# Keys by values in two products instead of three, the features' sum on VectorE, and products kept across stage ends

**Trace summary.** One profiled execution on the slowest core, in us unless ns is written; L12 is line 12 of the kernel. 1 busy time (PEld: TensorE's weight loads), 2 busy tenths in 40 slices (PEclk: granted clock), 3 DMA queues, 4 the chain that ended last, 5 costly groups with the idle time before them and its releaser, 6 DMA issues. The chain is left out here.

```text
span 1473.1 us, 25239 instructions
## 1 busy us (share of the span) xinstructions
PE 1409.8 (96%) x9776; PEld 1338.7 (91%) x9778; DVE 753.0 (51%) x1523; ACT 605.8 (41%) x1334; POOL 311.5 (21%) x349
## 2 busy tenths in 40 slices
PE   6999999999999899999999999859999999999996
PEld 5899999999999899999999999859999999977774
DVE  7687562131413366766766766612231223267787
ACT  3388421121322466766766766511111212214444
POOL 2011000000000337448358356220000000000012
PEclk9999999999999999999999999979999999999999
DMA  9241632232413502212212203666031222473313
GB/s 241 46 100 34 214 108 77 78 107 73 141 56 103 147 8 82 64 33 82 61 36 82 61 18 125 216 174 175 22 97 32 85 70 60 131 224 99 84 57 112
DMA packets 138930, 140.39 MB, mean 95 GB/s; under 512 B 41177, under 2 KB 126083, under 8 KB 138446
## 3 DMA queue, kind: packets, MB, share of 16 engines
q1 hardware_dynamic: 133707, 119.93, 27.7%
q0 software_dynamic: 5120, 19.06, 4.5%
HBM read 94.77 MB, written 44.19 MB: 94 GB/s over the span
## 5 line engine op out<-in xcount | busy, mean ns | idle before, releaser
L1335 ACT ACTIVATE att_feat<-att_ps_z,att_neg_max 125x256 f32<-125x256 f32 x320 | 132.9, 479 | 98.5 <-DVE att_neg_max L1457 52.3
L1457 DVE TENSOR_REDUCE att_neg_max<-att_ps_z 125x2 f32<-125x512 f32 x160 | 103.3, 683 | 55.1 <-PE att_ps_z L1582 54.1
L1278 POOL TENSOR_TENSOR att_k_lo<-att_feat,att_k_hi 125x512 fp32r<-125x512 f32 x80 | 108.4, 1373 | 5.2 <-ACT att_k_hi L1344 2.0
L1933 PE MATMUL sage_ps_a<-late_p,late_adj 125*125 125x256 f32 x400 | 96.5, 281 | 0.0
L1935 PE MATMUL sage_ps_a<-late_p,late_adj 125*125 125x256 f32 x400 | 96.4, 281 | 0.0
L1847 ACT ACTIVATE sage_mean<-sage_ps_a,all_inv_col 125x256 f32<-125x256 f32 x40 | 19.0, 476 | 183.0 <-PE sage_ps_a L1935 183.0
L144 PE MATMUL sage_ps_p<-late_wn_hi,turned_hi 128*125 128x256 f32 x272 | 77.4, 285 | 15.5 <-DVEq L1907 15.5
L144 PE MATMUL sage_ps_s<-late_ws_hi,turned_hi 128*125 128x256 f32 x320 | 90.0, 281 | 1.8 <-DVE sage_mid L1894 1.4
L144 PE MATMUL sage_ps_p<-graph_wide_hi,turned_hi 128*125 128x256 f32 x320 | 89.8, 281 | 0.7 <-PEq L157 0.7
L145 PE MATMUL sage_ps_p<-graph_wide_lo,turned_hi 128*125 128x256 f32 x320 | 89.8, 281 | 0.0
L145 PE MATMUL sage_ps_s<-late_ws_lo,turned_hi 128*125 128x256 f32 x320 | 89.8, 281 | 0.0
(11 more groups left out here) (334 smaller groups left out, 4500.8 us busy)
## 6 DMA issues: line engine op xcount, KB each, us to landing
sage_raw_f<-in_L_ffn_w SPq DMA_DIRECT2D x16, 512.0 KB, 4.1
adj_dram<-graph_adj SPq DMA_DIRECT2D x1, 5468.8 KB
late_adj<-adj_dram POOLq DMA_DIRECT2D x5, 1093.8 KB, 9.1
att_raw_v<-v SPq DMA_DIRECT2D x8, 625.0 KB
oT_hi<-att_att_hi SPq DMA_DIRECT2D x40, 125.0 KB, 1.7
oT_lo<-att_att_lo SPq DMA_DIRECT2D x40, 125.0 KB, 1.9
sage_x_in<-in_x SPq DMA_DIRECT2D x40, 125.0 KB
mid<-sage_mid SPq DMA_DIRECT2D x40, 125.0 KB
```

Source lines behind the costliest of these rows:

```text
L1278: nc.gpsimd.tensor_tensor(k_lo[0:M, t % 2, :], feat[0:M, t % 2, :], k_hi[0:M, t % 2, :].bitcast(F32), ALU.subtract).then_inc(k_ready, 1)
L1335: last = nc.scalar.activation(feat[0:M, t % 2, h * NF:(h + 1) * NF], ps_z[t % 2][0:M, h * NF:(h + 1) * NF], ACT.Exp, bias=neg_max[0:M, t % ...
L1457: nc.vector.tensor_reduce(neg_max[0:M, t % 2, :], ps_z[t % 2][0:M, :].rearrange("p (h f) -> p h f", h=2), AX_X, ALU.max, negate=True).then ...
L1933: pe.matmul(ps_a[t % 2][0:M, 0:PW], adj[0:M, t // 2, a, of(t)], p_hi[a], start=(a == 0), stop=False)
```

**Old kernel.**

| what | before |
|---|---|
| median of 3 runs | 1477.09 us |
| profiled execution, its span | 1474.94 us, 1473.1 us |
| PE, DVE, ACT, POOL busy, share of the span | 96%, 51%, 41%, 21% |
| 500 to 700 us: PE, DVE, ACT, POOL busy | 198.81, 128.95, 133.16, 117.00 of 200 us |
| 700 to 900 us: PE, DVE, ACT, POOL busy | 199.57, 139.61, 138.51, 107.93 of 200 us |
| 900 to 1000 us: PE busy, granted clock | 78.19 of 100 us, 0.90 |
| PE's wait at the start of sage1, attention, tail | 15.5, 4.2, 2.4 us |
| loads of the adjacency by GpSimd, issue to landing | 9.1 us (median of 5, 1093.8 KB each) |

**Computes.**

```python
xn = _layernorm(x)                                   # x: 1250 nodes x 1024
x = x + gnn(xn, src, dst, ...) + mix(xn[None], ...)[0]
x = x + ffn(_layernorm(x)[None], ...)[0]

def mix(x, w_qkv, w_out, b_out, proj):               # 16 heads of 64, 256 features each
    q, k, v = split(x @ w_qkv); ...                  # to heads
    q_prime = exp(z_q - max(z_q)); k_prime = exp(z_k - max(z_k))   # z = einsum('bhtd,hdf->bhtf', ., proj)
    kv = jnp.einsum('bhtf,bhtd->bhfd', k_prime, v)
    k_sum = jnp.sum(k_prime, axis=2)
    z = 1.0 / (jnp.einsum('bhtf,bhf->bht', q_prime, k_sum) + 1e-06)
    out = jnp.einsum('bhtf,bhfd,bht->bhtd', q_prime, kv, z)
    return out.transpose(...).reshape(B, T, DIM) @ w_out + b_out
```

**Patch.** Values' high and low parts stand side by side in one tile of 128 columns and are multiplied by the keys' high part at once; the third product stays. The two halves of the result are added where it is turned: `pick` holds the identity twice, one above the other. The features' sum over nodes is made by VectorE (`add_k`), in a bank of PSUM, and turned by a product with ones. The first product of attention and that of the tail are moved to the end of the stage ahead, in banks that both stages share. Two loads of the adjacency go from GpSimd to SyncE, and `fill` is placed differently in the last pair.

```diff
 # sage0, end
+            pe.wait_ge(next_ready, 1)
+            for k in range(KC):
+                out = ps_p[1][:, 0:WIDTH[0]]
+                pe.matmul(out, next_hi[:, k, :], xT_hi[:, k, cols(0)], start=(k == 0), stop=False)
+                pe.matmul(out, next_hi[:, k, :], xT_lo[:, k, cols(0)], start=False, stop=False)
+                pe.matmul(out, next_lo[:, k, :], xT_hi[:, k, cols(0)], start=False, stop=(k == KC - 1))
 # attention, SyncE
                 for s in (0, 1):
                     store(hp, s)
+            sp.wait_ge(z_done, HP * 2 * NT)
+            for i in range(ADJ_EARLY):
+                spread_dma(sp, adj[:, i, :, :].bitcast(F32), adj_dram[:, :, 2 * i * M:2 * (i + 1) * M], adj_in[i])
             for s in (2, 3, 4):
                 store(HP - 1, s)
 # attention, GpSimd
             for s in (2, 3, 4):
                 split_att(HP - 1, s)
-            pool.wait_ge(z_done, HP * 2 * NT)
-            pool.wait_ge(g_done["q"], HP * CT)
-            for i in range(ADJ_EARLY):
-                spread_dma(pool, adj[:, i, :, :].bitcast(F32), adj_dram[:, :, 2 * i * M:2 * (i + 1) * M], adj_in[i])
 # attention, ScalarE: features()
                     if t < 2:
                         act.wait_ge(q_turned, hp * NT + (t + 1))
+                    else:
+                        act.wait_ge(k_summed, hp * NT + (t - 1))
 # attention, VectorE
+            def add_k(hp, t):
+                dve.wait_ge(feat_ready, hp * (2 * NT) + (t + 3))
+                if t:
+                    dve.wait_ge(k_summed, hp * NT + t)
+                if t == NT - 1 and hp:
+                    dve.wait_ge(kv_turned, hp)
+                to = k_sum if t == NT - 1 else ps_t[0]
+                if t == 0:
+                    nc.vector.tensor_copy(to[0:M, :], feat[0:M, 0, :]).then_inc(k_summed, 1)
+                else:
+                    nc.vector.tensor_tensor(to[0:M, :], ps_t[0][0:M, :], feat[0:M, t % 2, :], ALU.add).then_inc(k_summed, 1)
...
                     if hp and s < 3:
                         invert(hp - 1, 2 + s)
+                    add_k(hp, 2 * s)
                     if s in KEEP:
                         keep("q", hp, KEEP[s])
+                    add_k(hp, 2 * s + 1)
 # attention, TensorE: add_kv()
-                for n, (l, r) in enumerate(((v_hi, k_hi), (v_lo, k_hi), (v_hi, k_lo))):
-                    if n == 2:
-                        pe.wait_ge(k_ready, hp * NT + (t + 3))
-                    for h in range(2):
-                        at = slice(h * NF, (h + 1) * NF)
-                        last = pe.matmul(ps_kv[0:VW, at], l[0:M, t, h, :], r[0:M, t % 2, at],
-                                         start=(t == 0 and h == 0 and n == 0), stop=(t == NT - 1 and n == 2),
-                                         skip_group_check=True)
+                for h in range(2):
+                    at = slice(h * NF, (h + 1) * NF)
+                    pe.matmul(ps_kv[:, at], v[0:M, t, h, :], k_hi[0:M, t % 2, at], start=(t == 0 and h == 0),
+                              stop=(t == NT - 1), skip_group_check=True)
+                pe.wait_ge(k_ready, hp * NT + (t + 3))
+                for h in range(2):
+                    at = slice(h * NF, (h + 1) * NF)
+                    last = pe.matmul(ps_kv[0:HD, at], v[0:M, t, h, 0:HD], k_lo[0:M, t % 2, at], start=False,
+                                     stop=(t == NT - 1), skip_group_check=True)
 # attention, TensorE: turn_kv()
+                pe.wait_ge(k_summed, (hp + 1) * NT)
...
                 for f in range(4):
-                    last = pe.transpose(ps_o[:, f * VW:(f + 1) * VW], kvT[:, f * P:(f + 1) * P], ident[0:VW, 0:VW])
+                    part = slice(f * P, (f + 1) * P)
+                    pe.matmul(ps_o[:, f * VW:f * VW + HD], kvT[:, part], pick[:, 0:HD], start=True, stop=True)
+                    last = pe.matmul(ps_o[:, f * VW + HD:(f + 1) * VW], k_sum[0:M, part], pick[0:M, HD:VW], start=True,
+                                     stop=True)
 # attention, TensorE: start and end
-            gemm("k", 0, 0, CT * KC, start_up=True)
+            pe.sem_inc(g_done["k"], 1)
+            gemm("k", 0, KC, (CT - 1) * KC, start_up=True)
...
+            fill(EARLY, 0, KC // 2)
             multiply(HP - 1, 3)
+            fill(EARLY, KC // 2, KC)
             multiply(HP - 1, 4)
-            for t in range(EARLY, FILL):
+            for t in range(EARLY + 1, FILL):
                 fill(t, 0, KC)
 # sage1, end
+            pe.wait_ge(out_ready, 2)
+            pe.wait_ge(o_in, 64)
+            exact_product(pe, ps_p[0][0:M, :].rearrange("p (a n) -> p a n", n=PW),
+                          [(o_first[0][:, 0, k, :], o_first[0][:, 1, k, :], out_parts[:, :, 0, k, :], out_parts[:, :, 1, k, :])
+                           for k in range(KC)])
 # tail, TensorE
-            product(0, 0)
+            pe.sem_inc(x_done, 1)
```

More of the change, by code:

```diff
@@ L733, in stage_sage0 @@
 def stage_sage0(nc, space, before, w_neigh, w_self, bias, ffn_w1T, ffn_w2T, xT_hi, xT_lo, adj, adj_dram, wide, inv_col,
-                ident, ones_r, unit_w, hT_hi_dram, hT_lo_dram, w1T_dram, w2T_dram, w_next):
+                ident, ones_r, unit_w, hT_hi_dram, hT_lo_dram, w1T_dram, w2T_dram, w_next, kept_banks):
     with ExitStack() as stack:
@@ L760, in stage_sage0 @@
         scale = space.sb("scale", [P, 2], F32)
-        ps_p = [m.bank(f"ps_p{i}") for i in range(2)]
+        ps_p = kept_banks
         ps_s = [m.bank(f"ps_s{t}") for t in range(CT)]
@@ L791, in stage_sage0 @@
         next_hi_ready = m.sem("next_hi_ready")
+        next_ready = m.sem("next_ready")
         f_in = m.sem("f_in")
@@ L1000, in _ @@
                     dve.wait_ge(next_hi_ready, 1)
-                    nc.vector.tensor_tensor(next_lo, next_raw, next_hi.bitcast(F32), ALU.subtract)
+                    nc.vector.tensor_tensor(next_lo, next_raw, next_hi.bitcast(F32), ALU.subtract).then_inc(next_ready, 1)
                     for t in range(CT):
@@ L1099, in stage_attention @@
                     hT_hi_dram, hT_lo_dram, next_raw, w_next, wn_hi, wn_lo, p_parts, v_out, h_out, k_first, adj,
-                    adj_dram):
+                    adj_dram, kept_banks):
     with ExitStack() as stack:
@@ L1118, in stage_attention @@
         qf_lo = space.sb("qf_lo", [P, 2, 4, PAIR], F32R)
-        kvT = space.sb("kvT", [VW, 2 * NF], F32)
+        kvT = space.sb("kvT", [P, 2 * NF], F32)
         kv_hi = space.sb("kv_hi", [P, 4, P], F32R)
@@ L1124, in stage_attention @@
         raw_v = space.sb("raw_v", [P, NT, 2, HD], F32)
-        v_hi = space.sb("v_hi", [P, NT, 2, VW], F32R)
-        v_lo = space.sb("v_lo", [P, NT, 2, VW], F32R)
+        v = space.sb("v", [P, NT, 2, 2 * HD], F32R)
+        v_hi, v_lo = v[:, :, :, 0:HD], v[:, :, :, HD:2 * HD]
         raw_p = space.sb("raw_p", [P, 2 * NF], F32)
@@ L1132, in stage_attention @@
         att = space.sb("att", [P, PAIR], F32)
-        ps_g = [m.psum(f"ps_g{i}", [P, BANK]) for i in range(2)]
+        pick = space.sb("pick", [P, VW], F32)
+        k_sum = space.sb("k_sum", [P, 2 * NF], F32)
+        ps_g = kept_banks
         ps_z = [m.psum(f"ps_z{i}", [P, BANK]) for i in range(2)]
@@ L1160, in stage_attention @@
         k_ready = m.sem("k_ready")
+        k_summed = m.sem("k_summed")
         kv_added = m.sem("kv_added")
@@ L1263, in split_v @@
                 pool.wait_ge(kv_added, hp * NT + 2)
-                nc.gpsimd.tensor_copy(v_hi[0:M, :, :, 0:HD], raw_v[0:M, :, :, :]).then_inc(v_hi_ready, 1)
+                nc.gpsimd.tensor_copy(v_hi[0:M, :, :, :], raw_v[0:M, :, :, :]).then_inc(v_hi_ready, 1)
                 pool.wait_ge(v_hi_ready, hp + 1)
-                nc.gpsimd.tensor_tensor(v_lo[0:M, :, :, 0:HD], raw_v[0:M, :, :, :], v_hi[0:M, :, :, 0:HD].bitcast(F32),
+                nc.gpsimd.tensor_tensor(v_lo[0:M, :, :, :], raw_v[0:M, :, :, :], v_hi[0:M, :, :, :].bitcast(F32),
                                         ALU.subtract).then_inc(v_ready, 1)
@@ L1284, in _ @@
             before.clear()
-            pool.wait_ge(blank, 2)
             split_v(0)
@@ L1333, in features @@
                         act.wait_ge(k_ready, hp * NT + (NT + 2))
+                        act.wait_ge(k_summed, hp * NT + (NT - 1 + t))
                 for h in range(2):
@@ L1351, in keep_kvT @@
                 act.wait_ge(kv_added, hp * NT + (NT + 2))
-                nc.scalar.copy(kvT[:, :], ps_kv[0:VW, :]).then_inc(kvT_ready, 1)
+                nc.scalar.copy(kvT[:, :], ps_kv[:, :]).then_inc(kvT_ready, 1)
             def keep_kv(hp):
@@ L1532, in keep_p @@
                                         ALU.subtract).then_inc(p_ready, 1)
-            nc.vector.memset(v_hi[:, :, :, HD:HD + 1].bitcast(F32), 1.0)
-            nc.vector.memset(v_hi[:, :, :, HD + 1:VW].bitcast(F32), 0.0).then_inc(blank, 1)
-            nc.vector.memset(v_lo[:, :, :, HD:VW].bitcast(F32), 0.0).then_inc(blank, 1)
             dve.sem_inc(w_hi_ready["k"], 1)
@@ L1543, in _ @@
             split_w("k", 1)
```

(37 more changed lines are left out.)

**After the run.** Run time went up by 0.89%.

The changed kernel takes 1492.03 us (median of 4 runs, 1489.11 to 1494.25), beside 1478.01 us for the kernel before on the same chips: ratio 1.0089, 95% interval 1.0073 to 1.0105. The forecast was 1456 us, 1442 to 1468.

A forecast was written before the change was run, and what follows sets the result against it. TensorE was taken to set attention's pace, busy 199.57 of 200 us. Attention's loop -9, its start -3, the tail's start -2 and sage1's start -7 sum to -21 us, giving 1456 us, range 1442 to 1468.

The forecast's parts named there:

- a gain of 9 us: In attention's loop: saved products, dearer turning and new waits for VectorE were to net about -9 us.
- 160 products less: In attention's 80 tiles: two of six products go, 0.118 us each, taking 18.9 us off the path.
- Turning keys by values costs 0.5 us more a pair: In attention: turning grows from 4 to 8 full float32 products a pair; no row priced these, +4 us taken.
- 0.8 us of waits a pair: In the keys' half of attention: exponentials wait for VectorE's additions, 0.8 us a pair, +6 us.
- if it becomes the limit, 1487 us: VectorE as limit: 4 us of new waits a pair (32 us), stores behind the adjacency; 1487 us; slower 0.03.
- The additions' size: VectorE in attention: 80 additions of 125x512 at 674 ns, 54 us in all, 6.7 us a pair.
- Their share: VectorE's load in attention was to rise from about 70% to near 87%, with a pair at 51 us.
- The forecast's slower outcome: Whole kernel: slower if VectorE becomes the limit and stores behind the adjacency return the gap; 1487 us, chance 0.03.
- The product moved ahead of attention gives 3 us: At attention's start: the moved product, about 4.5 us, fills most of TensorE's 4.18 us wait, -3 us.
- that ahead of the tail 2 us: At the tail's start: the moved product gives -2 us of the 2.4 there.
- The adjacency's loads on SyncE give 7 us at sage1's start: At sage1's start: loads issued about 10 us earlier on SyncE cut TensorE's 15.47 us wait, -7 us with clock recovery.
- what the forecast named: At sage1's start: the last stores queue behind the moved loads, and each split waits for the store before.

**Why the prediction was wrong.**

It forecast 1456 us; the kernel takes 1492 us and is slower than before. The main cause is attention's new arithmetic: with it alone, and everything at the ends of stages left as it was, the kernel takes 1490.5 us, against 1477.5 us. The forecast had a gain of 9 us there. Per pair of heads, TensorE has 2.36 us less for the products saved, 1.49 us more for turning the result, and stands 1.26 us for GpSimd and 0.87 us for the queries' first exponentials, where it stood next to nothing before.

- **TensorE sets the pace, so 160 products less (two of six for each of 80 tiles, 0.118 us each) are 18.9 us less.** The price of a product was right: a tile's products went from 0.71 to 0.47 us. The step that failed is that the saving lies on the path. Eight of ten tiles are multiplied in the keys' half of a pair, and there TensorE's 27.26 of 27.35 us hid a second engine just behind it: GpSimd, busy 23.07 us with splits that follow one another and, between them, waiting for the stores of its results. After the change TensorE is busy 1.66 us less in that half, which is only 0.69 us shorter, since TensorE now stands 1.26 us a pair for the low parts that GpSimd makes (0.02 us before). With GpSimd's low part of the keys cut to a quarter the half falls to 25.45 us and the whole kernel to 1482.9 us, 9.2 us less, and that wait is gone; the same cut in the kernel before gives nothing (ratio 0.9996). The forecast read a busy share near 100% as the only limit, and never looked at GpSimd, which is 21% busy over the span and 84% busy in that half.
- **Turning keys by values costs 0.5 us more a pair.** This term had no row and was mis-sized threefold: the eight full float32 products take 1.70 us where four transposes took 0.21, 1.49 us more a pair, 11.9 us in all. They stand in the queries' half, which TensorE fills, so they lengthen it in full; with the wait of 0.87 us it went from 28.55 to 30.47 us. The Trainium skill (TensorE: Matmul & The Clock Gate, Terms) calls the transpose mode four times faster for float32, and (Perfetto Trace Analysis, Transposes) advises against a standard matmul in its place; the traces agree in direction, with 1.70 beside 0.21 us for twice as many products. Of the 18.9 us at most 7 could have been gained, even with GpSimd out of the way.
- **VectorE comes near its limit and brings 0.8 us of waits a pair; if it becomes the limit, 1487 us.** The additions' size was right: VectorE's load grew by 6.5 us a pair, from 38.27 to 44.78 us (6.7 forecast). Their share was not: a pair takes 57.13 us and took 55.90, not the 51 that the forecast divided by, so the share rose from 68% to 78% and not to 87%. Where the waits fall was wrong too. In the keys' half the additions cost nothing that shows: with them left out VectorE is 5.9 us less busy there, and a pair still takes 57.04 us. But a pair's last addition stands ahead of the queries' first maxima in VectorE's program; these start 1.95 us after the projection instead of 0.97, and TensorE stands 0.87 us a pair there, 7 us in all. That this comes near the forecast's 0.8 us and 6 us is luck, as it is another wait, at one place a pair. It is read from the traces: no kernel had that place empty. The forecast's slower outcome came about, with GpSimd and not VectorE as the limit of the keys' half.
- **The product moved ahead of attention gives 3 us, that ahead of the tail 2 us.** Both signs were wrong: with the two products back in place the kernel takes 1483.6 us, 8.4 us less. In attention TensorE's wait at the border shrank from 4.18 to 1.2 us, and waits of 2.7 and 4.5 us came behind it. A wait of TensorE at a stage's start is not bought off by work moved ahead of the stage's end. The stage ends when that work ends, and only then are the next stage's first loads asked for: in attention 2.05 us later (483.44 instead of 481.39 us), in the tail 3.5 us further behind the last addition. And these loads, with the splits of what they bring, are what TensorE then waits for. In the tail they also got slower: the weights' megabyte landed 11.6 us after its request instead of 5.9, because SyncE no longer waited for its last store and asked for three tiles at the same moment and not 1.4 us later. With the tiles held back until the weights were there, the weights took 5.7 us, the tail's first addition came 10.6 us after its start instead of 16.5, and the kernel took 1488.7 us (within the noise of the changed kernel's 1492.0).
- **The adjacency's loads on SyncE give 7 us at sage1's start.** The direction was right, and the traces fit the mechanism, that the stage's end waits for loads that GpSimd has under way: TensorE's wait fell from 15.47 to 11.2 us, 4.3 us. What is left of it is what the forecast named: GpSimd waited 10.65 us for a store queued behind those loads. Together with the moved fill products they are worth 6.9 us (1490.5 to 1483.6 us), about what was forecast; no kernel separates the two.

Left open: the kernel without VectorE's additions is 5 us slower than with them, and only 2 us of that are found (a two-column copy in the last addition's place took 0.95 us, and TensorE stood 1.13 us a pair at the queries' start); and with the product back in the tail, the weights still took 8 us to land, 2 us more than before the change, though the tiles were again asked for 1.4 us after them.

**What to carry to other kernels.**

Before a saving on an engine that is near 100% busy is counted, take the busy times of all engines stage by stage, and ask which is next: the saving ends where the second engine's chain begins, here after 0.7 us of 1.9. After the change, read the waits and not the busy times: VectorE was as busy as GpSimd in that half, and only GpSimd held TensorE up. Work added to an engine with time to spare still delays what stands behind it in that engine's program, here the first maxima of the next half. Work moved from the start of a stage to the end of the one before shortens nothing if the next stage's loads start at that border: move the loads, not the product. And a transpose replaced by a product with an identity, so as to add two halves on the way, is to be priced as full products, here 1.70 us beside 0.21.

**What the runs showed of the hardware.**

- Four float32 transposes of 66 columns take 0.21 us on TensorE; eight full float32 products, of 64 and 2 columns in turn, take 1.70 us, two records each, and those of 2 columns hardly less than those of 64 (0.20 and 0.25 us from start to start).
- A copy of 125x2 float32 by VectorE took 0.94 to 0.96 us seven times and 1.79 us once, against 0.69 us for an addition of 125x512. Each of the eight began while a cast of GpSimd (1.04 us, the last one 1.89) was running and ended within 0.04 us after that cast's end.
- A load of 1 MB asked for by GpSimd lands in 5.7 us alone, in 5.9 to 8.0 us when SyncE asks for 1.5 MB 1.4 us after it, and in 11.6 to 12.4 us when the two requests stand within 0.4 us; in stretches of 2 us the DMA share is 0.95 to 1.05 while both run and 0.72 to 0.74 while the weights run alone. The Trainium skill (DMA: Bandwidth & Descriptors, Issuing engines are not separate DMA queues) says that transfers run on the same 16 engines whoever starts them; the traces agree.
- A semaphore that GpSimd counts up behind a DMA request rises before the issuing of the request is over: the waiting engine's own request started 0.1 us after GpSimd's, which took 0.92 us.
